# Third sweep of a Chebyshev graph kernel: split blocks and y pairs of two columns loaded by two

### What does this kernel compute?

```python
def gnn0(x, L, weights, bias):            # L is adj, 8192 x 8192 fp32; x is 8192 x 64
    T_prev, T_curr = x, L @ x
    out = T_prev @ weights[0] + T_curr @ weights[1]
    for k in range(2, 4):
        T_next = 2.0 * (L @ T_curr) - T_prev
        out = out + T_next @ weights[k]
        T_prev, T_curr = T_curr, T_next
    return out + bias

def gnn1(t, x, A):
    outer = 0.01 * jnp.sum(x * (A @ x), axis=1, keepdims=True)
    return 1.0 - 0.1 * x - outer

x = layernorm(x + gnn0(x, adj, weights, bias))
x = layernorm(x + gnn1(t, x, adj))
```

### What does the change do?

Split blocks of rows 5 to 15 of DOWN3 become twins of their neighbours (in odd rows the last one with the diagonal). The y pairs of columns 8 to 13 are made for two columns at once, as twins, in the even rows 10, 12 and 14. Half of them stand in that row behind the split blocks up to the last two, and the others are given out over the next two rows behind the second split block. From the third sweep on the plan may wait longer for two neighbouring slots (4.9 us instead of 1.2 by its own model).

```diff
+BY_TWO_FROM = 8
...
+def column_pairs(j, c):
+
+    one, other = pair(j, c), pair(j, c + 1)
+    for a, b in zip(one.halves, other.halves):
+        together(a[0], b[0])
+    return [one, other]
...
     for r in range(5, nb):
-        new = yielded(r - 1)
-        n_late = len(new) if r == nb - 1 else len(new) // 2
-        late, early = new[:n_late], waiting
-        waiting = new[n_late:]
-        before = lower(r)
-        items = before[:2] + early + before[2:r - 1] + late[0::2] + before[r - 1:] + late[1::2] + [diagonal(r)]
+
+        last = diagonal(r)
+        before = by_two(lower(r) + ([last] if r % 2 else []))[:r]
+        if r - 1 < BY_TWO_FROM or r == nb - 1:
+            new = yielded(r - 1)
+            n_late = len(new) if r == nb - 1 else len(new) // 2
+        elif r % 2:
+            new, n_late = [], 0
+        else:
+            new = [b for j in range(4) if r - 2 >= 2 * j + 2 for b in column_pairs(j, r - 2)]
+            n_late = len(new) // 4 * 2
+
+        n_early = len(waiting) // 2 if r % 2 and r > BY_TWO_FROM + 2 and r < nb - 1 else len(waiting)
+        late, early = new[:n_late], waiting[:n_early]
+        waiting = waiting[n_early:] + new[n_late:]
+        items = before[:2] + early + before[2:r - 1] + late[0::2] + before[r - 1:] + late[1::2] + [last]
+        if r % 2 == 0 and r - 1 >= BY_TWO_FROM:
+            items = before[:2] + early + before[2:r - 2] + late + before[r - 2:] + [last]
...
+    patience, third = LOAD_US / 2, p.down3[0].items[0]
     for blocks, time in events:
+        if third in blocks:
+            patience = 2 * LOAD_US
...
-            if b.twin and id(b.twin) not in ready and by_pair < never and by_pair <= max(moved, at) + LOAD_US / 2:
+            if b.twin and id(b.twin) not in ready and by_pair < never and by_pair <= max(moved, at) + patience:
```

### What does the profiler show before the change?

One profiled execution on the slowest core, in us unless ns is written; L12 is line 12 of the kernel. 1 busy time (PEld: TensorE's weight loads), 2 busy tenths in 40 slices (PEclk: granted clock), 3 DMA queues, 4 the chain that ended last, 5 costly groups with the idle time before them and its releaser, 6 DMA issues.

```text
span 1664.0 us, 18531 instructions
## 1 busy us (share of the span) xinstructions
PE 1628.2 (98%) x7380; PEld 1036.1 (62%) x7380; DVE 1072.0 (64%) x1142; ACT 819.6 (49%) x879; POOL 136.2 (8%) x135
## 2 busy tenths in 40 slices
PE   8999999999999999999999999999999999999987
PEld 5444545566666767688888886556555665676432
DVE  1123434466676877888988987866666766777357
ACT  1112333455555655677777775544444554555111
POOL 0100000000011123000000000211111111000000
PEclk8999999999999999999999999999999999999999
DMA  9999999999999998999999996999999999999997
GB/s 393 412 421 428 428 428 427 428 428 427 428 428 427 425 390 349 363 360 372 377 379 374 377 379 265 410 399 414 411 421 420 421 421 421 421 421 421 421 422 308
DMA packets 75733, 668.26 MB, mean 402 GB/s; under 512 B 8448, under 2 KB 10624, under 8 KB 10880
## 3 DMA queue, kind: packets, MB, share of 16 engines
q1 hardware_dynamic: 73312, 664.96, 97.8%
q10 hardware_dynamic: 2336, 2.13, 0.4%
HBM read 664.96 MB, written 2.10 MB: 401 GB/s over the span
## 4 chain that ended last, share of the span: by engine, by line
PE 86%; DMA 10%; DVE 2%; ACT 1%; issue 0%; SPq 0%; DVEq 0%
PE acc L819 18%; PE acc L821 17%; PE acc L823 17%; PE acc L835 12%; DMA a_ring<-a_blocks 10%; PE spare L848 6%; PE side L848 3%; PE side L835 2%; PE spare L946 2%; DVE a_low L1034 1%; PE spare L819 1%; PE turned L892 1%; PE turned L848 1%; PE spare L821 1%; PE spare L823 1%; PE spare L835 1%
## 5 line engine op out<-in xcount | busy, mean ns | idle before, releaser
L1034 DVE TENSOR_TENSOR a_low<-a_ring,a_high 128x1024 fp32r<-128x1024 f32 x718 | 880.3, 1257 | 227.4 <-ACT a_high L621 213.8
L621 ACT ACTIVATE a_high<-a_ring 128x1024 fp32r<-128x1024 f32 x718 | 742.4, 1057 | 337.9 <-PE acc L823 220.0
L819 PE MATMUL acc<-a_high,operand 128*128 128x512 f32 x1268 | 503.7, 397 | 3.5 <-DVE a_low L1034 3.5
L821 PE MATMUL acc<-a_low,operand 128*128 128x512 f32 x1268 | 494.7, 390 | 0.0
L823 PE MATMUL acc<-a_high,operand 128*128 128x512 f32 x1268 | 494.0, 390 | 0.0
L835 PE MATMUL side<-a_ring,raw 128*64 128x512 f32 x656 | 306.0, 603 | 0.0
L835 PE MATMUL acc<-a_ring,raw 128*64 128x512 f32 x664 | 302.9, 603 | 2.7 <-DMA a_ring<-a_blocks 2.7
L819 PEld LDWEIGHTS acc<-a_high,operand 128*128 128x128 f32 x1268 | 238.1, 188 | 83.3 <-issue 20.3
L823 PEld LDWEIGHTS acc<-a_high,operand 128*128 128x128 f32 x1268 | 238.1, 188 | 51.4
L821 PEld LDWEIGHTS acc<-a_low,operand 128*128 128x128 f32 x1268 | 238.3, 188 | 46.8
L835 PEld LDWEIGHTS acc<-a_ring,raw 128*64 128x64 f32 x664 | 83.3, 137 | 147.8 <-issue 139.4
(11 more groups left out here) (116 smaller groups left out, 910.2 us busy)
## 6 DMA issues: line engine op xcount, KB each, us to landing
a_ring<-a_blocks SPq DMA_DIRECT2D x377, 1024.0 KB, 9.3
a_ring<-a_blocks SPq DMA_DIRECT2D x127, 2048.0 KB, 17.4
a_ring<-x_halves SPq DMA_DIRECT2D x2, 1024.0 KB, 13.2
out<-total ACTq DMA_DIRECT2D x7, 256.0 KB, 9.6
a_ring<-a_blocks SPq DMA_DIRECT2D x2, 512.0 KB, 17.1
out<-total ACTq DMA_DIRECT2D x2, 128.0 KB, 1.7
sq<-weights SPq DMA_DIRECT2D x2, 64.0 KB, 2.9
bias_all<-bias ACTq DMA_DIRECT2D x1, 32.0 KB, 3.0
```

The source lines that it names most:

```text
L621: act.activation(a_high[:, n % HALVES, :], a_ring[:, b.slot, part], ACT.Copy).then_inc(s_high, 1)
L819: nc.tensor.matmul(bank, rounded, a_high[:, n % HALVES, part], start=first and t == 0, stop=False, skip_group_check=True)
L821: nc.tensor.matmul(bank, rounded, a_low[:, b.slot, t * wide:(t + 1) * wide], start=False, stop=False, skip_group_check=True)
L1034: nc.vector.tensor_tensor(a_low[:, b.slot, part], a_ring[:, b.slot, part], a_high[:, n % HALVES, :], ALU.subtract).then_inc(s_low, 1)
```

### How long did it take before?

| what | value |
|---|---|
| median of 3 runs | 1665.91 us (1664.62 to 1667.84) |
| the profiled execution, its own time | 1665.85 us |
| its span | 1664.0 us |
| TensorE matmul busy | 1628.2 us (98%) |
| VectorE busy | 1072.0 us (64%) |
| ScalarE busy | 819.6 us (49%) |
| read from HBM | 664.96 MB, 401 GB/s over the span with what is written |
| chain that ended last, by engine | PE 86%, DMA 10%, DVE 2%, ACT 1% |

### What did the forecast say?

The prediction took one unbroken stream of loads in the third sweep to end the kernel: 6.7 us at most x 0.8 = 5.3, less 0.3 for idle, so 5.0 us off, giving 1660.9 us, range 1657.5 to 1665.5.

### What happened to the run time?

New time over old: 1.0024, so close to no change.

The changed kernel takes 1669.77 us (median of 12 runs, 1668.59 to 1672.07), the kernel before 1665.92 us (median of 12 runs beside it). The ratio is 1.0024 with a 95% interval of 1.0016 to 1.0032: slower by 2.7 to 5.3 us. The spans of the two profiled executions differ by 4.2 us (1668.2 and 1664.0).

What follows compares the result with a forecast made beforehand.

Steps and rivals of the forecast that it cites:

- the end is the end of the stream of loads: Third sweep, from about 1040 us: one unbroken stream of loads at 421 GB/s ends the kernel, not TensorE.
- TensorE has time to give: Behind 1560 us TensorE is busy only 36.49 of 40 us, so it has idle time at the end.
- the stream would run faster with loads by two: Third sweep: 428 GB/s as in the first sweep instead of 421; at most 6.7 us off for 164 twin blocks.
- the forecast saving of 0.041 us a block: Third sweep: a block of 1.049 MB takes 2.45 us at 428 GB/s instead of 2.49 us at 421.
- four fifths of the twins would be loaded together: Third sweep: a share of 0.8 of the twins loads by two, making 6.7 us into 5.3 us.
- the queue would hardly idle: Third sweep: little idle of the load queue, taken as 0.3 us off the 5.3 us gain.
- a hold of up to 4.9 us: Third sweep: the plan may hold a load back by up to 4.9 us to get its pair.
- a reserve of five loads: In 1100:1500 loads land 12.9 us after issue (median), about five deep; loads by two shrink this reserve.
- The forecast's own warning: Third sweep: waiting for neighbouring slots stops the stream a dozen times for about 0.7 us, 8 us against 5 gained; 1669 us.
- the new places of the y pairs matter little: Third sweep: the forecast sum has no term for the new order; bytes, matmuls and closing part were to stay.

### Why was the prediction wrong?

The prediction was 1660.9 us, 5.0 us faster, with a chance of 0.08 that it would be slower by over 0.2%. Measured were 1669.77 against 1665.92 us, slower by 2.7 to 5.3 us.

**The main cause.** Loads are issued in order, each once its slot is free. A load by two waits for the later of two neighbouring slots, and every load behind it waits with it though its own slot is free. In 1040:1180, where loads by two begin, only 3.4 single loads were under way in the kernel before (8.5 us from issue to landing, 2.49 us a block). After the change the issues paused for 8 to 14 us at four places, the queue ran empty, and the 16 DMA engines stood still from 1048 to 1052 and from 1162 to 1166 us (share 0.03), with two shorter dips. The stretch carried 379 GB/s in place of 406: 3.8 MB, or 9.0 us of a stream that sets the end of the kernel; the faster rate behind it gave 3.8 us back. With only the early twins put into the kernel before (14 loads by two, rows 5 to 8) it took 1674.36 in place of 1666.41 us, a ratio of 1.0046 (1.0032 to 1.0059), with stops at the same places.

**Point by point.**

- That the end is the end of the stream of loads, and TensorE has time to give: right. In the stops TensorE stayed 100% busy, and the loss showed behind 1500 us as longer waits for blocks.
- That the stream would run faster with loads by two: right in kind. 1180:1500 went from 421 to 426 GB/s, 1.6 MB or 3.8 us. 60 loads by two were issued there, 120 blocks, for which the forecast saving of 0.041 us a block gives 4.9 us. That the loads by two raise the rate, and not the longer queue, shows in the kernel with the early twins alone: behind 1180 its single loads were longer under way (19.6 us against 13.8) and stayed at 421 GB/s. The Trainium skill, page "DMA: Bandwidth & Descriptors", section Bandwidth, has the rate still rise beyond 1 MB for single transfers issued from GpSimd. The trace agrees in direction for a stream of loads issued by SyncE, by 1 to 2% from 1 to 2 MB.
- That four fifths of the twins would be loaded together: too low. All 82 were. That is the other face of the error: the plan got every pair because it was allowed to wait for it. With the old, short wait it made 42.
- That the queue would hardly idle (0.3 us taken, for which no row was given): this is the step that failed. The forecast set a hold of up to 4.9 us, by the plan's own model, against a reserve of five loads. The depth of five came from the median of 1100:1500, and the first rows of the sweep have 3.4; the longest wait at the head was 14.2 us. The cost was 9.0 us in place of 0.3. The forecast's own warning, stops worth 8 us and a time of 1669 us, came out close in the sum, though as two stops of 4 us and two dips, all within 120 us, and not as a dozen of 0.7.
- That the new places of the y pairs matter little: right within the error. With them alone the kernel took 1666.40 us, ratio 1.0003 (0.9994 to 1.0012).

**What the stops hang on.** They are no fault of rows 5 to 8. With these rows single again the kernel took 1669.41 us, and the stream fell to 330 GB/s at 1200:1220, where loads by two then began behind a wait of up to 10.4 us. With twins only from row 12 on, in the new order, it took 1670.26 us and fell to 323 GB/s at 1340:1360. With the old, short wait in the plan it took 1668.97 us: no stop, but 408 in place of 421 GB/s while single and double loads alternated. Only with the old order of pairs and twins for the split blocks from row 12 on was the time that of the kernel before: 1665.96 against 1665.66 us, ratio 1.0004 (0.9995 to 1.0013), 2.8 us lost at the beginning and 1.0 us regained up to 1500. A passage from single loads to loads by two cost 2.8 to 9 us wherever it was put, and the 1 to 2% of rate from there to the end of the sweep never returned more than that. Behind the passage waits of up to 10.4 us cost nothing: the changed kernel has 30 of them in 1180:1500, at 426 GB/s.

What sets the size of the loss stays open. The depth of the queue alone doesn't: the two kernels that began at row 12 had single loads 13.8 and 14.8 us under way just ahead of it and lost 2.8 and 4.6 us, so the deeper queue lost more. Which slots happen to be free as neighbours at the passage wasn't tested by itself. The new order may have a part in it beyond rows 5 to 8: all three kernels that began later and came out slower had the new order, and the one that did not had the old. A ring that has its slots in pairs from the start of the sweep wasn't tried.

### What carries over to other kernels?

Where an in-order queue feeds a ring, a larger load is paid with the time that the head waits for its last slot. Compare that wait with the time from issue to landing in the very stretch where the larger loads begin, not with a median over the whole phase. A wait shorter than that is no safe sign either: with waits of 8.9 and 7.8 us against 14.8 us from issue to landing, one kernel here still lost 4.6 us where its loads by two began. And where TensorE is 100% busy while the stream stands still, look for the price later: add up the bytes per stretch against the kernel before, since lost bytes come back as waits at the end.

### What did the runs show of the hardware?

The DMA share hides part of a loss. In the kernel before it reads 1.00 in 1040:1180 and 1.01 in 1180:1500, but the rates are 406 and 421 GB/s, both with single loads of 1 MB; from issue to landing they take 8.5 us in the first and, in 1300:1400, 14.0 us. The stretch with the shorter queue is the slower one at nearly the same share. In slices of 2 us most of the difference becomes visible: eight of the 70 slices of the first stretch have a share of 0.88 to 0.92 and 279 to 360 GB/s, which is 1.5 of the 2.1 MB that it lacks, and 1180:1320 has none below 0.93. That the short queue is the reason was not tested by itself. A queue longer than 14 us brought nothing more: with single loads landing 19.6 us after issue the rate stayed at 421 GB/s. For a stream, GB/s is the row to read.
